# An audio block on one core: the end of its token stage as one merged list of steps

## The edit

The two draining iterations become one list, `FINISH`, whose triples also name the batch (0 for batch 14, 1 for batch 15; all but C is batch 15). Within it, the five early key turns and ScalarE's copies become five steps G 0 to G 4, between steps of the last batch, and the casts two steps "high" and "low". For the last batch alone: the operations behind the sums and statistics are done half by half (`at_once`), the second half of the normalised rows is made on VectorE, with a semaphore of its own, `last_hn2`, and in `soft` the product for `row` comes after the two for `probs`. The order of batch 14's steps within attention changes as the list shows.

```diff
-        PEEL_IN, TAIL = 4, 2
+        PEEL_IN = 4
+
+        FINISH = [("T", 0, 0), ("C", "z0", 0), ("C", "zg0", 0), ("C", "o0", 0), ("C", "w0", 0), ("K", "dq0", 0),
+                  ("C", "o1", 0), ("C", "zq0", 0), ("S", 0, 0), ("T", 1, 0), ("C", "w1", 0), ("C", "zq1", 0),
+                  ("C", "z1", 0), ("C", "zg1", 0), ("T", 2, 0), ("C", "s0", 0), ("C", "s1", 0), ("T", 3, 0), ("S", 1, 0),
+                  ("T", 4, 0), ("T", 5, 0), ("C", "rows", 0), ("C", "h20", 0), ("C", "h21", 0), ("K", "dv", 0),
+                  ("K", "dq1", 0), ("C", "out", 0), ("C", "st0", 0), ("V", 0, 0), ("C", "hn0", 0), ("S", 2, 0),
+                  ("V", 1, 0), ("T", 6, 0), ("C", "st1", 0), ("T", 7, 0), ("S", 3, 0), ("V", 2, 0), ("D", 0, 0),
+                  ("C", "hn1", 0), ("C", "zg0", 1), ("S", 4, 0), ("T", 8, 0), ("V", 3, 0), ("T", 9, 0), ("C", "t0", 0),
+                  ("S", 5, 0), ("T", 10, 0), ("C", "t1", 0), ("V", 4, 0), ("C", "r", 0), ("D", 1, 0), ("V", 5, 0),
+                  ("C", "o0", 1), ("C", "max", 0), ("C", "rt", 0), ("C", "z0", 1), ("C", "s0", 1), ("C", "zq0", 1),
+                  ("C", "w0", 1), ("C", "ex", 0), ("C", "o1", 1), ("C", "zq1", 1), ("C", "soft", 0), ("C", "z1", 1),
+                  ("C", "w1", 1), ("G", 0, 1), ("C", "hn0", 1), ("C", "h20", 1), ("C", "zg1", 1), ("C", "t0", 1),
+                  ("C", "t1", 1), ("C", "s1", 1), ("G", 1, 1), ("C", "r", 1), ("C", "st0", 1), ("G", 2, 1),
+                  ("C", "rt", 1), ("C", "h21", 1), ("C", "out", 1), ("C", "ex", 1), ("C", "st1", 1), ("G", 3, 1),
+                  ("G", 4, 1), ("G", "high", 1), ("C", "hn1", 1), ("C", "max", 1), ("G", "low", 1), ("C", "soft", 1),
+                  ("C", "rows", 1)]
...
-            for i in range(NB, NB + TAIL):
-                iteration(i // 2, i % 2, False, i < NB + 1, True)
+            for stage, what, late in FINISH:
+                part(stage, what, Batch(NB // 2 - 1, late if stage == "C" else 1))
...
+        def at_once(b, what):
+            half = int(what[-1])
+            if last(b):
+                return slice(*HALF[half]), half + 1
+            return (slice(0, NC), 1) if half else None
...
-                if (stage, what) == ("C", "s1"):
-                    need(eng, "zs_done", b.count(2, 2))
+                if (stage, what) in (("C", "s0"), ("C", "s1")) and at_once(b, what):
+                    own, n = at_once(b, what)
+                    need(eng, "zs_done", b.count(2, int(what[1]) + 1))
                     need(eng, "h2_done", b.count(2, 2, back=1))
-                    eng.tensor_tensor(ve2[:, :], ss2[:, :], expo[:, 2, :], ALU.add).then_inc(S["ve2_done"], 1)
-                    need(eng, "ve2_done", b.count(1, 1))
-                    eng.tensor_tensor(rs2[:, :], ve2[:, :], expo[:, 0, :], ALU.pow).then_inc(S["rs2_done"], 1)
+                    eng.tensor_tensor(ve2[:, own], ss2[:, own], expo[:, 2, own], ALU.add).then_inc(S["ve2_done"], 1)
+                    need(eng, "ve2_done", b.count(1, n))
+                    eng.tensor_tensor(rs2[:, own], ve2[:, own], expo[:, 0, own], ALU.pow).then_inc(S["rs2_done"], 1)
...
-                if (stage, what) == ("C", "z0") and last(b):
-                    for n in range(BANKS - 1):
-                        turn(n)
+                if stage == "G" and what not in ("high", "low"):
+                    turn(what)
...
+                if (stage, what) == ("C", "hn1") and last(b):
+                    need(eng, "mr3_done", b.count(1, 2))
+                    need(eng, row_out[b.par], b.m * 16)
+                    need(eng, "h2t_ps", b.count(2, 2, back=2))
+                    for c in chunks(1):
+                        ins = eng.tensor_scalar(row[:, b.par, c, 0:D], h2[:, b.par, c, :], rs3[:, c:c + 1], mr3[:, c:c + 1],
+                                                ALU.mult, ALU.add)
+                    ins.then_inc(S["last_hn2"], 1)
```

More of the change, by code:

```diff
@@ L434, in store_rows @@
             def store_rows(b):
-                hold(eng, "hn2_done", b.count(2, 2))
+                if last(b):
+                    hold(eng, "last_hn2", 1)
+                hold(eng, "hn2_done", b.count(2, 1 if last(b) else 2))
                 hold(eng, "probs_row", b.count(1, 1))
@@ L729, in part @@
                                    ).then_inc(S["zsq_done"], 1)
-                if stage == "C" and what in ("hn0", "hn1"):
+                if stage == "C" and what in ("hn0", "hn1") and not (what == "hn1" and last(b)):
                     half = int(what[-1])
@@ L952, in part @@
                     half = int(what[-1])
-                    need(eng, "hn2_done", b.count(2, half + 1))
+                    if half and last(b):
+                        eng.wait_ge(S["last_hn2"], 1)
+                    else:
+                        need(eng, "hn2_done", b.count(2, half + 1))
                     need(eng, "z_done", b.count(2, half + 1))
@@ L1295, in part @@
                     need(eng, "zg_done", b.count(2, half + 1))
-                    need(eng, "rs2_done", b.count(1, 1))
+                    need(eng, "rs2_done", b.count(1, half + 1 if last(b) else 1))
                     for c in chunks(half):
@@ L1305, in part @@
                         eng.bn_stats(st3[:, c, :], h2[:, b.par, c, :]).then_inc(S["stats3"], 1)
-                    if half:
-                        base = NC + 5
-                        need(eng, "stats3", b.count(base, NC))
+                    if at_once(b, what):
+                        own, n = at_once(b, what)
+                        base, seen = NC + 5, (SG + 5) * half + SG if last(b) else NC
+                        need(eng, "stats3", b.count(base, seen))
                         need(eng, "mr3_done", b.count(1, 1, back=1))
-                        eng.tensor_tensor(tmp3[:, 0, :], st3[:, :, 1], st3[:, :, 4], ALU.add).then_inc(S["stats3"], 1)
-                        eng.tensor_tensor(tmp3[:, 1, :], st3[:, :, 1], st3[:, :, 4], ALU.subtract).then_inc(S["stats3"], 1)
-                        eng.scalar_tensor_tensor(out=tmp3[:, 2, :], in0=st3[:, :, 2], scalar=D * EPS_LN, in1=st3[:, :, 5],
+                        eng.tensor_tensor(tmp3[:, 0, own], st3[:, own, 1], st3[:, own, 4], ALU.add).then_inc(S["stats3"], 1)
+                        eng.tensor_tensor(tmp3[:, 1, own], st3[:, own, 1], st3[:, own, 4], ALU.subtract).then_inc(S["stats3"], 1)
+                        eng.scalar_tensor_tensor(out=tmp3[:, 2, own], in0=st3[:, own, 2], scalar=D * EPS_LN, in1=st3[:, own, 5],
@@ L1313, in part @@
                                                  op0=ALU.add, op1=ALU.add).then_inc(S["stats3"], 1)
-                        need(eng, "stats3", b.count(base, NC + 3))
-                        eng.tensor_scalar(mv3[:, :], tmp3[:, 0, :], -0.5, None, ALU.mult).then_inc(S["stats3"], 1)
-                        eng.scalar_tensor_tensor(out=tmp3[:, 1, :], in0=tmp3[:, 1, :], scalar=0.25, in1=tmp3[:, 1, :],
+                        need(eng, "stats3", b.count(base, seen + 3))
+                        eng.tensor_scalar(mv3[:, own], tmp3[:, 0, own], -0.5, None, ALU.mult).then_inc(S["stats3"], 1)
@@ L1318, in part @@
+                        eng.scalar_tensor_tensor(out=tmp3[:, 1, own], in0=tmp3[:, 1, own], scalar=0.25, in1=tmp3[:, 1, own],
                                                  op0=ALU.mult, op1=ALU.mult).then_inc(S["stats3"], 1)
-                        need(eng, "stats3", b.count(base, NC + 5))
-                        eng.scalar_tensor_tensor(out=ve3[:, :], in0=tmp3[:, 2, :], scalar=1.0 / D, in1=tmp3[:, 1, :],
+                        need(eng, "stats3", b.count(base, seen + 5))
+                        eng.scalar_tensor_tensor(out=ve3[:, own], in0=tmp3[:, 2, own], scalar=1.0 / D, in1=tmp3[:, 1, own],
@@ L1340, in part @@
                     rb = lsum[:, 1, :].unsqueeze(2).to_broadcast([C, NC, NE])
-                    eng.tensor_tensor(row[:, b.par, :, D:ROW], lg[:, :, :], rb, ALU.mult).then_inc(S["probs_row"], 1)
+                    if not last(b):
+                        eng.tensor_tensor(row[:, b.par, :, D:ROW], lg[:, :, :], rb, ALU.mult).then_inc(S["probs_row"], 1)
                     by_group = lg[:, :, :].rearrange("p c (g e) -> p g c e", g=EGROUPS)
```

24 lines of the change are left out of this document (14 added, 10 removed).

## The computation

```python
conv = conv1d(x, kernel, 9 taps)                 # 742 tokens x 128
h = relu(tanh(conv * scale(window norm)) + bias)
q, k, v = split(layernorm(h) @ Wqkv + bqkv)      # 8 heads of 16
o = causal linear attention with decay(q, k, v)  # by heads
h = h + layernorm(o @ Wout + bout) * gamma + beta
x2 = layernorm(h)
probs = softmax(x2 @ W_router + b_router)        # 32 experts
# then over all 16 * 742 tokens: for each expert e the 371 tokens with the highest probs[:, e]
h[token] += probs[token, e] * (silu(x2[token] @ W_up[e // 4] + b_up) @ W_down[e] + b_down)
```

## The kernel as it stood

| | us |
|---|---|
| median of 3 runs | 947.21 (943.19 to 950.94) |
| the profiled execution | 945.82 |
| its span, first to last instruction | 944.0 |

### One profiled run, no edit

One profiled execution on the slowest core, in us unless ns is written; L12 is line 12 of the kernel. 1 busy time (PEld: TensorE's weight loads), 2 busy tenths in 40 slices (PEclk: granted clock), 3 DMA queues, 4 the chain that ended last, 5 costly groups with the idle time before them and its releaser, 6 DMA issues. The chain is left out here.

```text
span 944.0 us, 24241 instructions
## 1 busy us (share of the span) xinstructions
PE 806.0 (85%) x8156; PEld 636.0 (67%) x8156; DVE 616.4 (65%) x2233; ACT 507.6 (54%) x1074; POOL 401.5 (43%) x430
## 2 busy tenths in 40 slices
PE   5899999999999999999986347888888888798872
PEld 4687778777887778877765236667666677676662
DVE  3569888898888988888884474665454655532310
ACT  2667768777687677776764452443434443422320
POOL 6122322223221232223312002565676777778784
PEclk9899999999999999999997556776888987999996
DMA  3001211212022120211110102333343344344432
GB/s 114 2 2 44 65 40 48 64 42 63 21 63 63 42 63 21 63 53 52 45 56 22 39 2 80 63 65 53 69 81 70 66 71 74 74 81 74 88 47 21
DMA packets 70502, 51.02 MB, mean 54 GB/s; under 512 B 10240, under 2 KB 66816, under 8 KB 70432
## 3 DMA queue, kind: packets, MB, share of 16 engines
q1 hardware_dynamic: 50976, 36.37, 13.2%
q0 software_dynamic: 19456, 13.74, 10.4%
HBM read 29.84 MB, written 20.23 MB: 53 GB/s over the span
## 5 line engine op out<-in xcount | busy, mean ns | idle before, releaser
L623 POOL DMA_INDIRECT out_dram<-tqk,idx x96 | 155.3, 1618 | 68.4 <-DVE tqk L1509 34.2
L613 POOL DMA_INDIRECT f<-token_rows,idx x96 | 97.3, 1014 | 53.2 <-issue 44.1
L839 PE MATMUL pa<-wc,xT 128*128 128x128 f32 x768 | 104.0, 279 | 7.3 <-DMA wc<-in_L_tok_kernel_dram 6.2
L563 POOL TENSOR_TENSOR wnorm<-wnorm,expo 128x6 f32<-128x6 f32 x16 | 21.2, 1324 | 204.8 <-DVE wnorm L1160 176.5
L839 PEld LDWEIGHTS pa<-wc,xT 128*128 128x128 f32 x768 | 95.8, 196 | 7.6 <-issue 7.6
L1048 PE MATMUL po<-qb 114*128 114x128 f32 (+1 forms) x576 | 90.7, 320 | 0.8 <-ACT qb L784 0.8
L1048 PEld LDWEIGHTS po<-qb 114*128 114x128 f32 (+1 forms) x576 | 83.8, 225 | 1.9 <-issue 1.4
L906 PE MATMUL pst<-sv,kt 128*128 128x136 f32 x352 | 77.1, 301 | 7.4 <-DVE state L1261 7.3
L906 PEld LDWEIGHTS pst<-sv,kt 128*128 128x128 f32 x352 | 55.9, 192 | 25.7 <-DVE state L1261 15.8
L1247 DVE TENSOR_TENSOR P<-scores,causal 128x512 f32<-128x512 f32 x96 | 66.0, 687 | 5.2 <-PE po L930 3.0
L704 ACT ACTIVATE qb<-f,turn_of 128x384 f32<-128x384 f32 x128 | 67.9, 603 | 0.0
(11 more groups left out here) (243 smaller groups left out, 1938.8 us busy)
## 6 DMA issues: line engine op xcount, KB each, us to landing
token_rows<-row SPq DMA_DIRECT2D x16, 480.0 KB, 3.0
xT<-in_x_cols_dram SPq DMA_DIRECT2D x17, 388.0 KB, 3.5
out_dram<-h SPq DMA_DIRECT2D x16, 384.0 KB, 3.1
spare<-in_L_ffn_W_up_dram SPq DMA_DIRECT2D x32, 170.5 KB
qb<-in_L_ffn_W_down_dram SPq DMA_DIRECT2D x32, 114.0 KB
xr<-in_x_rows_dram SPq DMA_DIRECT2D x17, 192.0 KB, 3.0
qb<-in_L_ffn_W_down_dram SPq DMA_DIRECT2D x32, 56.5 KB
f<-token_rows,idx POOLq DMA_INDIRECT x96
```

The source lines that it names most:

```text
L613: eng.indirect_dma_start(out=xg[0:n, e.par, t, :], out_offset=None, in_=rows[:, :], in_offset=bass.IndirectOffsetOnAxis(ap=idx[0:n, e.slot ...
L623: eng.indirect_dma_start(out=out_rows, out_offset=bass.IndirectOffsetOnAxis(ap=idx[0:n, e.slot, t:t + 1], axis=0), in_=yw[0:n, e.par, t, : ...
L839: eng.matmul(dst, xT[:, b.par, a:a + C], wc[:, t, :], start=(t == 0), stop=False)
```

## Forecast, written ahead of the run

No engine bounds the token stage's end, but a chain of dependent small steps ahead of the search. Front 3.4 plus tail 4.8 gave 8.2 us: 937.6 against the profiled run, 939.0 against the median, put at 938.5; range 933 to 944.

## Measured

New time over old: 0.9919, so faster.

| | before | changed |
|---|---|---|
| median, 20 runs each | 947.15 us (940.45 to 951.67) | 940.83 us (930.75 to 949.5) |
| ratio, changed over before | | 0.9919 (95%: 0.9897 to 0.9942) |
| profiled execution, span | 944.0 us | 944.3 us |

The medians of all 20 runs stand 6.3 us apart and the means 5.9; the ratio says 7.7 us (5.5 to 9.8) and leaves out three slow runs of the changed kernel (946.62, 946.74 and 949.50), the profiled one among them. The forecast was 8.2 us, 938.5 in all. The profiled execution of the changed kernel took 946.62 us and lies near the upper end of its runs; so the gain is not seen in its span, and has to be read by stages.

What follows compares the result with a forecast made beforehand.

Steps and rivals of the forecast that it cites:

- (a): Last batch behind D1: key turns no longer in a block ahead of `w1`, so `z1` comes sooner; gain 2.2 us.
- (b): `z1` to the last `ve3`: norm sums by halves take 6.6 us instead of 7.35; gain 0.7, bounds −0.5 to +1.3.
- (c): Last normalised rows shared by ScalarE and VectorE: `t1` 13.5 us after D1 instead of 17.9; this part gains 1.5.
- (d): `t1` to softmax sum: wait for search constants (0.65 us) gone, turns 1 and 2 add 0.5; net gain 0.15.
- (e): Softmax end: product for `row` goes behind the two that the last turn needs; gain 0.28 us.
- (f): Merged list up to D1 of batch 15: D1 3.4 to 4.0 us sooner if TensorE's clock doesn't fall, otherwise 0.7 to 1.
- One for one: Search and expert stage: each microsecond off the last key copy moves everything behind it equally, if later stages keep pace.
- The signs: Profile after: right if last copy 21 to 22 us behind D1; wrong if expert stage changes by more than 3 us.
- R1: Batch 15's attention: TensorE's clock falls again before V5; gain only 5.6 us, 940.2 against the profiled run; chance 0.17.
- R2: Tail: turns, `t1`, `r` and `rt` also run at 2.4 GHz; 1.4 us more, 9.6 in all, 936.2; chance 0.16.
- R3: Tail shortens less: halves give nothing, copies delay steps, or first `rs2` is late; gain 6 us, 940; chance 0.12.
- R4: Expert stage gets another clock pattern: 0.01 less mean clock costs 2.7 us; 959 at 0.75; chance 0.07, either direction.

Runs made afterwards that it cites:

- `b_one`: Kernel before plus one 128x128 TensorE product ahead of state product 8 of batch 15; ratio 1.0002 (0.9974 to 1.003) to the kernel before.
- `u_block`: Changed kernel with the five early key turns and copies back in one block ahead of `w1` of the last batch; one run, 938.73 us.
- `u_whole`: Changed kernel with the last batch's norm sums and statistics whole again, `s1` ahead of `h20`; one run, 934.91 us.
- `b_busy`: Kernel before with nine more 128x128 TensorE products where it waited in batch 15's attention; ratio 1.0034 (1.0001 to 1.0066).
- `t_delay`: Changed kernel with ten idle VectorE products between last key turn and the copy that begins the search; median 945.50 us, against 935.69 for the changed kernel.
- `after_again`: The changed kernel itself, unaltered, timed again on one chip with the delayed kernel; median 935.69 us, ratio 0.9938 (0.9895 to 0.998) to the kernel before.
- `i_turns`: Changed kernel with search constants ahead of the last max, key turns 1 to 3 right behind turn 0, turn 4 and casts moved; 936.71 us, ratio 0.992.

## Review

### Why the prediction came out as it did

The sum was 8.2 us off the start of the search. In the two profiles it is 10.1; in time 6.3 by the medians, 7.7 by the ratio. So the time came close to the forecast partly by luck, because two misses face each other: by the marks the change is worth 1.9 us more than the sum, and the profile that the sum was made against had a fall of the clock that costs up to 3.0 us and doesn't show in the times. Beside `b_one` the last copy is 7.2 us sooner.

*(a) turns and (b) halves.* `z1` ended 4.31 behind D1 (4.2 forecast), the last `ve3` 10.82 (10.8 forecast). Both right in size, and `u_block` and `u_whole` show the two mechanisms, at other prices. Part (a) hangs on the clock as well: in `b_one`, with the block at 2.4 GHz, `z1` ended 5.00 behind D1, so moving the block is worth 2.1 us beside the kernel before's profiles and 0.7 beside that one. Part (b) counted 0.7 for the halves; undoing them costs 3.0, since they also carry most of part (c). The contention of GpSimd's `zg1` with `h20` was there: 1.26 us for three beside 0.87 alone. The added small operations cost 0.16 each over three columns, as over six; they are six (L1343 to L1353 run twice), not the seven of the prediction, and took 0.8 us as it said.

*(c)* `t1` began 12.97 behind D1, forecast 13.5. The term that was too large is GpSimd's power, taken as 1.32 whatever its width. Over three columns it took 0.85, in GpSimd's timeline of the changed kernel:

```profile
513.20 0.85 POOL L620 TENSOR_TENSOR rs<-ve,expo 128x3 f32<-128x3 f32 x1 [2.35 <-DVE ve L1353]
514.13 0.19 POOL L622 TENSOR_TENSOR mr<-mv,rs 128x3 f32<-128x3 f32 x1
```

VectorE's three tensor_scalar took 0.86, against 0.85 taken. From the last `ve3` to `t1` the gain is 2.05 us, forecast 1.5.

*(d), (e)* From `t1` to the softmax sum 5.45 (5.5 forecast), and from the sum to the copy 1.84 (2.3). There the last turn ran at 2.4 GHz, 0.66 us instead of 1.12. Together the tail gained 5.9 us, 4.8 forecast.

*(f), the front.* D1 3.4 to 4.0 us sooner, measured 4.2; the clock stayed at 1.0 from 493 to 503.2, as forecast, and TensorE was busy 2.89 of the 3.3 us ahead of 496.3, forecast 2.8. But the step gave all of the gain to the clock and the end of the list. The runs split it otherwise: about 2.0 us come ahead of T5, where I had put the change at nothing or a small loss ("The chain of states runs through that slack"); behind T5 the kernel before needs 15.3 us, `b_one` with the old order and the clock up 13.2, the changed kernel 13.1. So 2.1 are the clock, and 0.1 the order there; `b_busy` with its nine products needs 13.6. Nor is it shown that the filling kept the clock up: in `b_one` TensorE was busy only 2.19 of those 3.3 us, and there was no fall either.

*One for one.* Passed on by `t_delay`: 9.8 us by the medians for 9.81 put in, 7.9 by the means. What doesn't show in the times are the 2 to 4 us that the profile of the kernel before promises beyond. The sum was made against an execution whose clock fell at a costly place, and I took that place as the kernel's own. `b_busy` and `b_one` show that it isn't fixed by the code.

*The signs.* Of the signs of being right, the last copy 21 to 22 us behind D1 failed (20.3). Of the signs of being wrong one appeared: the expert stage from the end of the search on was 10.3 us longer. It belongs to the execution and not to the change: behind the last copy `after_again` took 411.1 us, the first profile of the same kernel 421.7. A bound of 3 us was too tight for a stage that differs by 3.8 us between three executions of the kernel before.

*The rivals.* R1 (clock falls again before V5) was in none of the nine profiles with the new front. R2's mechanism was there only for the last turn: the transposes of the rows ran at 1.2 GHz in the changed kernel (0.90 us for three), and `i_turns`, built for it, didn't bring it. R3's late `rs2` wasn't there: it ended at 506.2, `h20` began at 506.5 on VectorE's own order. R4 is what spreads the runs: from the first gather to the last the profiles have 331.1 us (`u_whole`, clock 0.89 there) to 345.0 (changed, 0.83), and 334.6, 337.8 and 333.9 for three executions of the kernel before.

### What to carry to other kernels

Where a stage ends in a chain of small dependent steps ahead of a barrier, walk each engine's queue through the rows: each mark came out within about 0.6 us of such a count, and the whole within 1.9. A block of work that nobody waits for yet doesn't belong between two steps of the chain: taking it out was worth 2.1 us here, and putting it back into the new list cost 5.0. Splitting a chain in halves pays where it lets the next engines start early, although every small instruction of VectorE costs the same at half the width. But take no clock pattern of one profile as the kernel's: before a few microseconds are booked as gain, look whether the profile of before holds a fall of TensorE's clock on the path, and profile the same kernel until some executions have begun differently; a mark in the first batch tells. A control that differs by one instruction has to be read with its time: what happened before that instruction ran isn't its effect.

### What the runs showed of the hardware

Three executions of the kernel before, with their first D1 within 0.11 us of each other, had the fall of TensorE's granted clock at 496.4 to 496.6; two executions of the same steps that began 1.1 to 1.7 us sooner had it at 481.2 and 480.2, and none at 496. GpSimd's power over 128x3 took 0.85 us against 1.32 over 128x6, while its multiply and add hardly differed (0.19 and 0.21, 0.20 and 0.20). VectorE's small instructions over three and six columns took the same 0.15 to 0.17. Three VectorE products with two inputs took 1.26 to 1.35 us beside a GpSimd product and 0.86 to 0.88 without one.
